# The routing matmuls of a mixture-of-experts layer with bf16 operands in place of fp32

### Which function is being tuned?

```python
scores = softmax(x @ gate_w.T)                  # 64 experts
topk_w, topk_idx = top_k(scores, 8)
w_e = zeros((N, 64)).at[arange(N)[:, None], topk_idx].add(topk_w)
flat = w_e[:, inv_map]                          # (N, 8 groups, 8)
scalar = flat.sum(-1)
soft = softmax(where(flat == 0, -1e9, flat), axis=-1)
xg = x[:, None, :] + einsum('ngi,ghi->ngh', soft, mask_up_w)
g = einsum('ngh,gih->ngi', xg, gate_proj_w)
u = einsum('ngh,gih->ngi', xg, up_proj_w)
a = silu(g) * u
d = einsum('ngi,ghi->ngh', a, down_proj_w)
y = einsum('ng,ngh->nh', scalar, d)
```

### Which lines change?

The group-sum matrix, the permutation matrix, the broadcast matrix, and the tiles WET, FLT and NUMT that hold the routing weights become bf16. WT2, the operand of the broadcast, is the same tile as NUMT. The fp32 logits and weights that had shared NUMT's space (LG and WE) get fp32 space of their own.

```diff
-        "Sgrp": np.kron(np.eye(8, dtype=np.float32), np.ones((8, 8), np.float32)),
-        "Ggrp": ggrp, "Gmask": gmask.astype(BF), "Sg8": gmask.astype(np.float32),
+        "Sgrp": np.kron(np.eye(8, dtype=np.float32), np.ones((8, 8), np.float32)).astype(BF),
+        "Ggrp": ggrp.astype(BF), "Gmask": gmask.astype(BF), "Sg8": gmask.astype(np.float32),
...
-    din("Sgrp", (64, 64), F32); din("Ggrp", (64, 8 * 128), F32); din("Gmask", (64, 8), BF16)
+    din("Sgrp", (64, 64), BF16); din("Ggrp", (64, 8 * 128), BF16); din("Gmask", (64, 8), BF16)
...
-    WET  = f32v(153600, 1024)
-    FLT  = f32v(157696, 1024)
+    WET  = bfv(153600, 1024)
+    FLT  = bfv(157696, 1024)
...
-    NUMT = f32v(163840, 1024)
+    NUMT = bfv(163840, 1024)
...
-    GGRP = f32v(192512, 1024)
+    GGRP = bfv(192512, 1024)
...
-    SGRP = f32v(cst(256), 64)
-    PERM = f32v(cst(256), 64)
+    SGRP = bfv(cst(128), 64)
+    PERM = bfv(cst(128), 64)
...
-    LG = NUMT[:, 0:512]
+    LG = f32v(149504, 512)
...
-    WE = NUMT[:, 512:1024]
+    WE = f32v(151552, 512)
```

### What did one profiled run look like?

How to read it: one execution, slowest core, us unless ns; L and a number is a source line. 1 busy time by engine, 2 the same in 40 slices (tenths; PEclk the granted TensorE clock), 3 DMA queues, 4 the chain that set the end, 5 groups by cost and what they waited for, 6 DMA issues and landing times.

```text
span 3643.2 us, 34557 instructions; the slowest of 8 cores (3629.5 to 3643.2 us)
## 1 busy us (share of the span) xinstructions
PE 3117.5 (86%) x12790; PEld 1332.0 (37%) x12790; DVE 1084.1 (30%) x1358; ACT 412.4 (11%) x631; POOL 384.9 (11%) x350
## 2 busy tenths in 40 slices
PE   1246787788998699699999999999999999999986
PEld 1222332122222345434344343443443443443434
DVE  3542144433333113421412312213213214123113
ACT  1110012233333210000000000000000000000000
POOL 0000010000000010011111111111111111111110
PEclk9998797555555598589999999999999999999998
DMA  4212163000000271178667587677686676776755
GB/s 121 81 41 22 19 61 42 1 1 1 1 1 12 85 72 12 14 70 81 61 68 72 57 79 70 62 71 71 63 80 64 63 78 64 70 70 60 74 51 120
DMA packets 640662, 200.70 MB, mean 55 GB/s; under 512 B 632034, under 2 KB 632547, under 8 KB 639220
## 3 DMA queue, kind: packets, MB, share of 16 engines
q0 software_dynamic: 628208, 159.67, 45.7%
q1 hardware_dynamic: 12292, 38.82, 3.3%
HBM read 349.72 MB, written 8.39 MB: 98 GB/s over the span
## 4 chain that ended last, share of the span: by engine, by line
PE 76%; DVE 9%; DMA 7%; issue 4%; ACT 2%; DVEq 0%; SPq 0%; ACTq 0%; POOLq 0%
PE PS L1180 17%; PE PS L1186 17%; PE PS L1231 13%; DMA AR<-downT 5%; PE PS L739 4%; PE PS L698 3%; PE PS L528 3%; PE PS L744 3%; PE PS L694 2%; PE PS L840 2%; DVE AR L750 2%; PE PS L422 2%; PE PS L477 2%; PE PS L379 2%; PE PS L931 2%
## 5 line engine op out<-in xcount | busy, mean ns | idle before, releaser
L1180 PE MATMUL PS<-AR 128*128 128x512 bf16 x2816 | 842.0, 381 | 16.5 <-DVE AR L1147 16.5
L1186 PE MATMUL PS<-AR 128*128 128x512 bf16 x2816 | 842.0, 381 | 0.0
L1231 PE MATMUL PS<-AR 128*128 128x512 bf16 x2816 | 638.9, 383 | 38.1 <-DMA AR<-downT 20.1
L1231 PEld LDWEIGHTS PS<-AR 128*128 128x128 bf16 x2816 | 268.8, 99 | 412.9 <-issue 116.2
L1205 DVE TENSOR_TENSOR AR<-PS,AR 128x1024 bf16<-128x1024 f32 x88 | 107.8, 1225 | 1027.6 <-ACT AR L1200 1027.6
L1180 PEld LDWEIGHTS PS<-AR 128*128 128x128 bf16 x2816 | 276.0, 98 | 354.1 <-issue 26.1
L1186 PEld LDWEIGHTS PS<-AR 128*128 128x128 bf16 x2816 | 276.6, 98 | 335.4 <-issue 5.5
L1200 ACT ACTIVATE AR<-PS 128x1024 bf16<-128x1024 f32 x88 | 90.1, 1024 | 1828.6 <-PE PS L1186 1828.6
L1243 DVE TENSOR_TENSOR AR<-AR,PS 128x1024 f32<-128x1024 f32 x128 | 156.3, 1221 | 449.4 <-PE PS L1231 441.3
L719 ACT ACTIVATE AR<-PS,AR 128x384 bf16<-128x384 f32 (+3 forms) x365 | 208.9, 576 | 415.0 <-PE PS L698 316.9
L739 PE MATMUL PS<-AR 128*128 128x384 bf16 (+3 forms) x365 | 177.7, 487 | 82.0 <-DVE AR L727 81.1
(11 more groups left out here) (121 smaller groups left out, 1817.8 us busy)
## 6 DMA issues: line engine op xcount, KB each, us to landing
AR<-gateT POOLq DMA_DIRECT2D x88, 512.0 KB, 7.8
AR<-upT POOLq DMA_DIRECT2D x88, 512.0 KB, 9.6
AR<-downT POOLq DMA_DIRECT2D x128, 352.0 KB, 5.4
AR<-x_perm SPq DMA_DIRECT2D x48, 512.0 KB, 3.7
AR<-Wq POOLq DMA_DIRECT2D x16, 512.0 KB, 7.7
AR<-Wo POOLq DMA_DIRECT2D x16, 512.0 KB, 6.4
out<-AR SPq DMA_DIRECT2D x8, 1024.0 KB, 3.9
AR<-Wk POOLq DMA_DIRECT2D x4, 512.0 KB, 9.2
```

Source lines behind the costliest of these rows:

```text
L1180: fn = (lambda t_, hh=hh, tc=tc, psG=psG, sl=sg: nc.tensor.matmul(psG[:, tc * 512:(tc + 1) * 512], GSL[sl][:, hh * 128:(hh + 1) * 128], XG ...
L1186: fn = (lambda t_, hh=hh, tc=tc, psU=psU, sl=su: nc.tensor.matmul(psU[:, tc * 512:(tc + 1) * 512], USL[sl][:, hh * 128:(hh + 1) * 128], XG ...
L1231: fn = (lambda t_, it=it, tc=tc, psD=psD, sl=sd: nc.tensor.matmul(psD[:, tc * 512:(tc + 1) * 512], DSL[sl][:, it * 128:(it + 1) * 128], AP ...
```

### How fast was the old version?

| what | value |
|---|---|
| median of 2 runs | 3652.18 us (3645.8 to 3658.55) |
| the profiled execution, time | 3644.89 us |
| the profiled execution, span of the slowest core | 3643.2 us |
| TensorE matmul, busy | 3117.5 us (86%) |
| VectorE, busy | 1084.1 us (30%) |
| ScalarE, busy | 412.4 us (11%) |
| gate and up matmuls (lines 1180, 1186) | 842.0 + 842.0 us |
| down matmuls (line 1231) | 638.9 us |
| granted TensorE clock, mean of the slowest core | 0.869 |

### What was expected?

It took the routing tail as a serial chain of waits and TensorE as the expert loop's bound; 8.0 + 0.6 + 13, about 22 us of 3652, gave 3631 us, range 3616 to 3650 us.

### Did it help?

The edit saved 0.58% of the run time.

The changed kernel took 3628.95 us (median of 13 runs) against 3647.88 us (median of 12 runs), a ratio of 0.9942 with a 95% interval of 0.9927 to 0.9957. The medians are over all runs; the ratios, and the mean spans of a core over several runs that are given further down, leave out executions, and for the kernel with the broadcast alone four cores, in which a whole die was slowed at a lower granted clock. The profiled execution took 3623.16 us, and its slowest core spanned 3621.5 us (3643.2 before).

A forecast was written before the change was run, and what follows sets the result against it.

The forecast's parts named there:

- the three single pairs: Routing tail: the permutation, group sum and first broadcast matmul pairs in bf16 give back 2.64 + 2.64 + 2.74 = 8.0 us.
- the product: Routing tail: the VectorE product making the broadcast's operand, 1.23 us, may give 0.6 us with bf16 inputs and output.
- The seven later broadcasts: Expert loop, before the first down tile: broadcasts of 3.75 us at granted clock 0.50; 13 us taken as their total gain.
- two cases: After the wait before each later broadcast: low clock ends with the same work, 19 us, or lasts as long, 10 us.
- the second case: Low clock lasts as long as before; down matmuls fill it at half speed, each broadcast gives 1.4 us, 10 in all.
- Nothing else moves: the down tiles' fetches shift along: Rest of the kernel: no further gain or loss, since the fetches of the down tiles shift along.
- The other side: Seven boundaries: clock low 11 us longer, about 5.5 us each, 38 against 22 saved, 3668 us; no separate chance given.

The follow-up runs named there:

- second set of runs: The changed kernel run again, nothing altered, beside the kernel before on another chip: 3635.56 us against 3653.15, ratio 0.9966.
- the two other kernels with a long broadcast: Against the kernel before: only permutation and group sum in bf16, ratio 0.9987; the whole change with each bf16 broadcast matmul issued four times, ratio 0.9970.

### Why was the prediction right, and where it was right by luck?

The forecast was 22 us less, 3631 us, with 3616 to 3650 us as its range. The kernel took 3628.95 us against 3647.88, a ratio of 0.9942, which is 21 us; in a second set of runs the ratio was 0.9966, which is 12 us, with an interval of 3 to 21 us. Both lie in the range.

**The main cause.** A pair of fp32 matmuls of 512 columns held TensorE for 3.68 us in this trace, up to the next matmul, and a bf16 pair for 0.93 us. Ten such pairs stood where every other engine waited for TensorE or TensorE had nothing else to do. Over the eight cores' traces the change took 6.0 us from the routing tail, 2.5 us from the stretch from the first broadcast to the first gate tile, and 19.2 us from the seven waits before the down tiles, 27.7 us in all. That in the waits it is TensorE's time alone was shown by issuing each bf16 broadcast matmul four times: the waits went from 40.0 back to 57.8 us (59.1 with fp32). With the permutation and the group sum alone in bf16 the ratio was 0.9987, about 5 us. Not all of the 27.7 us reached the end: in the second set of runs a core's mean span fell by 13.4 us.

**The routing tail: right.** The forecast priced the three single pairs (permutation, group sum, first broadcast) at 8.0 us and the product at 0.6 by an estimate. The chain showed 2.62 + 2.62 + 2.74 and 0.53 us, 8.5 us.

**The seven later broadcasts: both cases happened at the boundary, and the sum was helped by luck.** The forecast gave two cases for the stretch at half clock behind the wait: it ends with the same work (2.7 us a broadcast, 19 in all) or lasts as long as before (1.4 us, 10 in all), and took 13 us. Counted over the 56 boundaries of the eight cores, the low stretch lasted 6.83 us 54 times and 10.24 us twice before the change. With it, it lasted 6.83 us 31 times and 3.41 us 25 times, the short ones where the fall had come late: 3.91 us or more after the last gate or up matmul, against 3.86 or less for the long ones. From the start of the broadcast to the end of the first down tile a boundary with a late fall took 7.04 us, against 10.11 before, and one with an early fall 8.30 us, against 9.76 where the stretch had been 6.83 us: 3.1 and 1.5 us gained, near the forecast's 2.7 and 1.4. In the second case the half-speed stretch was moved off the broadcast onto the first down tile (7.40 us, against 6.16 at a boundary of the same core with a late fall). On the mean the first down tile grew from 6.25 to 6.80 us, 3.9 us over seven boundaries, so the boundaries gave 19.2 - 3.9 = 15.3 us, against the 13 forecast. But less reached the end. With the broadcast alone in bf16 the mean span of cores 0 to 3 fell by 8.3 us, and issuing its matmuls four times lost 6.0 us of mean span, where the forecast has 2.7 for the first broadcast and 13 for the others, 15.7. With the waits filled by 18 unused matmuls the clock never fell there, the tile took 4.91 us and the kernel 0.9923 of the time before; that run shows that the clock makes the tile long.

**"Nothing else moves: the down tiles' fetches shift along": wrong, by some us.** The down phases grew by 8.1 us in the first pair of profiles, twice what the first tile explains, and in a second profile of the same kernel they were 748.7 us, not 753.5. About 1.4 us over seven boundaries is a longer step from the third down tile to the fourth (5.48 us before, 5.68 and 5.71 in the two profiles). The longer step from the second tile to the third (5.84 us before, 6.08 changed) was 5.74 in the second profile and is scatter. The gate and up phases lost 1.3 us in the first pair of profiles and more beside other runs: where a group ends, the granted clock fell to 0.50 for 3.41 us at 22 of 56 places before the change and at 27 and 30 in the two profiles with it. In the two other kernels with a long broadcast it fell there at 10 and 11 places, so 22 is itself high. Why a shorter broadcast brings these two losses was not settled. Nor was it whether weight transfers that meet have a part: with one gate and one up fetch moved away from the start of the down phase the step from the second tile to the third was 5.72 us, and 5.74 in the second profile, where nothing was moved.

**The other side: did not happen.** The rival was a clock that stays low 11 us longer at each boundary because the burst of work behind the wait is shorter. The longest low stretch behind a changed broadcast was 6.83 us, no longer than before. No row behind the forecast gives the 11 us; the longest such stretch before the change was 10.24 us.

That the total fell so near the forecast in the first set of runs has luck in it. The cores' mean span before the touched code was 3.9 us shorter there, which is scatter. The second set gave 9 us less, and the mean span of a core fell by 13 us, both there and as the sum of the two halves of the change, against the forecast's 22. The stretches that the change touches were priced well; what the rest of the expert loop took back was put at nothing.

### What carries over to other kernels?

Count an fp32 matmul on 0/1 matrices and small weights by where it stands: here 27.7 us hung on ten pairs, because the other engines waited. A gain at a boundary is not yet a gain at the end: of these 27.7 us about 13 reached the cores' mean span in the second set of runs. And before pricing a matmul that follows a wait, read the granted clock there: work taken out of a half-clock stretch can be replaced in it by the work behind, so bound the gain by both cases. If TensorE idles for 4 us in front of a long phase, the cost is in the phase, too: here keeping the clock up was worth 18 us of mean span, and the bf16 operands at the same boundaries 15.3 us at most.

### What did the runs show of the hardware that was not expected?

- Work that nobody reads made the kernel faster. With 18 unused matmuls in each of seven waits of 4.1 us, a core's mean span fell from 3613.9 to 3595.8 us. The Trainium skill, "TensorE: Matmul & The Clock Gate", section "HAM oscillation — how this bites in real kernels", tells of a matmul kernel whose waits for DMA throttle the engine before every tile, and advises to reorder the loop or pad the rows so that it stays at full clock. The traces here agree on the fall, with a wait for VectorE as the cause: 6.80 us for the tile behind it, and 4.91 with the wait filled.
- The low stretch did not shrink evenly with the work. It lasted 6.83 us at 54 of 56 boundaries before the change; with 2.7 us less work in it, it lasted 3.41 us at 25 of them and still 6.83 us at the other 31.
- At half clock the fp32 broadcast took 3.68 us to the next matmul, and four bf16 passes over the same columns 3.50.
- The order of the prefetches can cost as much as the change gave: with one gate and one up fetch moved to the end of the down phase the kernel took 1.0019 of the time before, though a core's mean span was 6.8 us below that before the change (3618.4 against 3625.2 us); in each run one core lay 18 to 31 us above the mean.
